# First Mamba unit prepared over three bank pairs, and final norms and the transformer's first loads inside the last unit

## What was changed

- First unit: its preparation has an order of its own (FIRST), over three pairs of banks: PAIR and those of Y and U. The weights of the context's projection are loaded first, and the diagonals are built before the squares. The block that loaded the identity is gone.
- The silu of z moves from step 30 of the unit before to step 1 of the unit itself.
- Softplus is reckoned in another way: ScalarE gets two more passes per pair of channel tiles (into DTX), VectorE four passes instead of five. Its two halves have semaphores of their own (s_dt, s_dt2); the first unit's second half runs between its first scans.
- Final norms of three sequences run in the last unit (LAST_AT), the fourth after it.
- W and VEC of the transformer's first layer are loaded by `prefetch` at the start of the last unit. W shares its memory (ARENA) with WA, XPAD, ALOG and BCF. ONES is loaded once.

```diff
-SILU_X, SILU_Z = 21, 30
+SILU_X, SILU_Z = 21, 1
+FIRST = [("ms", 0, 0), ("xz", 0, 1), ("xz", 1, 2), ("xz", 2, 0), ("xz", 3, 1), ("cv", 0, 2), ("cv", 1, 0), ("cv", 2, 1),
+         ("cv", 3, 2), ("xz", 4, 0), ("xz", 5, 1), ("xp", 0, 2), ("dt", 0, 0), ("dt", 1, 1), ("xz", 6, 0), ("dt", 2, 1),
+         ("dt", 3, 0), ("xz", 7, 1)]
+LAST_AT = {12: ("fn", 0), 17: ("fn", 1), 22: ("fn", 2)}
...
+        PAIRS = [PAIR[:, :, :]] + [ps[:, 0:1024].rearrange("p (a n) -> p a n", a=2) for ps in (Y, U)]
...
             def _(sp):
+                sp.dma_start(ZS[:, 0:2 * 2 * D], pre_w).then_inc(s_prew, 16)
+                sp.dma_start(XS[:, 0:2 * NB * NPRE], ctx_t).then_inc(s_prew, 16)
                 sp.dma_start(ONES[:, :], ones).then_inc(s_const, 16)
+                sp.dma_start(IDENT[:, :], ident).then_inc(s_ident, 16)
...
+                    if not prep:
+                        sp.wait_ge(s_sp, START + NU * (KI // KD))
+                        sp.wait_ge(s_nega, START + NU)
+                        sp.wait_ge(s_dt2, START + NU)
+                        prefetch(sp)
                     for j in range(NBB, NJ):
                         load_state(n, j)
...
             def _(pe):
-                pe.wait_ge(s_const, 32)
-                pe.wait_ge(s_h, 64)
+                pe.wait_ge(s_prew, 32)
...
+                        elif first_free(done[0]):
+                            pe.wait_ge(s_free, START + first_free(done[0]))
...
-                                act.activation(LG[:, two, :], E[:, two, :], ACT.Ln, bias=SHRC[:, 0:1],
-                                               scale=SHRINK).then_inc(s_sp, 1)
-                            if i == KI - 1:
+                                act.activation(LG[:, two, :], E[:, two, :], ACT.Ln, bias=SHRC[:, 0:1], scale=SHRINK)
+                                sq = DTX[:, bass.ds(off + (i - 1) * T, KD * T)].rearrange("p (c t) -> p c t", c=KD)
+                                own(act.activation(sq, E[:, two, :], ACT.Relu, bias=EDGC[:, 0:1], scale=-1.0))
+                                act.activation(sq, sq, ACT.Square, bias=EDGC[:, 1:2], scale=-HALF_ROOT).then_inc(s_sp, 1)
+                            if i == (KI - 1 if scan else 0):
...
                         if not part_two:
-                            own(dve.tensor_scalar(part, e, EDGE, -0.5, ALU.min, ALU.mult))
-                            own(dve.scalar_tensor_tensor(out=part, in0=part, scalar=1.0, in1=part, op0=ALU.add, op1=ALU.mult))
+                            own(dve.scalar_tensor_tensor(out=dt, in0=ln, scalar=0.0, in1=dt, op0=ALU.max, op1=ALU.add))
+                            own(dve.scalar_tensor_tensor(out=dt, in0=e, scalar=EDGE, in1=dt, op0=ALU.min, op1=ALU.add))
                         else:
-                            own(dve.scalar_tensor_tensor(out=dt, in0=part, scalar=-2.0, in1=dt, op0=ALU.mult, op1=ALU.add))
-                            own(dve.scalar_tensor_tensor(out=dt, in0=ln, scalar=0.0, in1=dt, op0=ALU.max, op1=ALU.add))
+                            own(dve.tensor_tensor(DT[:, bass.ds(o, KD * T)], DT[:, bass.ds(o, KD * T)],
+                                                  DTX[:, bass.ds(o, KD * T)], ALU.subtract))
                             own(dve.tensor_tensor(DTX[:, bass.ds(o, KD * T)], DT[:, bass.ds(o, KD * T)],
                                                   XS[:, bass.ds(o, KD * T)], ALU.mult))
-                            if k:
-                                dve.sem_inc(s_dt, 1)
+                            dve.sem_inc(s_dt2 if k else s_dt, 1)
...
+                        if n == 0 and j in (1, 2):
+                            softplus(0, KD, j == 2)
...
+                        if scan and not prep and j - 1 in LAST_AT:
+                            final_scale(LAST_AT[j - 1][1])
...
+        def prefetch(sp):
+
+            load_vec(sp, VEC, a["vecs"], s_vec, 0)
+            sp.dma_start(ARENA[:, :].rearrange("p (n c) -> p n c", n=NP),
+                         a["pair_w"][0:NP, :, :].rearrange("n p c -> p n c")).then_inc(s_w, 16)
```

More of the change, by code:

```diff
@@ L75, with first_free, window_uses, slot_uses @@
 END_AT = {6: ("O", 0), 8: ("O", 1)}
-SILU_X, SILU_Z = 21, 30
+SILU_X, SILU_Z = 21, 1
 SOFTPLUS = {27: (0, False), 28: (0, True), 30: (KD, False), 31: (KD, True)}
 NBB = 4
[L82 to L88, removed]
+FIRST = [("ms", 0, 0), ("xz", 0, 1), ("xz", 1, 2), ("xz", 2, 0), ("xz", 3, 1), ("cv", 0, 2), ("cv", 1, 0), ("cv", 2, 1),
+         ("cv", 3, 2), ("xz", 4, 0), ("xz", 5, 1), ("xp", 0, 2), ("dt", 0, 0), ("dt", 1, 1), ("xz", 6, 0), ("dt", 2, 1),
+         ("dt", 3, 0), ("xz", 7, 1)]
+def first_free(i):
+    return max([k + 1 for k in range(i) if FIRST[k][2] == FIRST[i][2]], default=0)
+def window_uses(scan, prep, end):
+    if not scan and prep:
+        return [u[:2] for u in FIRST]
+    return [u for j in range(NJ) for u in slot_uses(j, scan, prep, end)]
+def slot_uses(j, scan, prep, end):
+    return [at[j] for at, on in ((PREP_AT, prep), (END_AT, end), (LAST_AT, scan and not prep)) if on and j in at]
+LAST_AT = {12: ("fn", 0), 17: ("fn", 1), 22: ("fn", 2)}
 N_PREP = len(PREP_AT)
 N_END = len(END_AT)
+N_LAST = len(LAST_AT)
 def before(n, prep, end):
[L97 to L102, removed]
+    return prep * min(n + 1, NU) + end * max(n - 1, 0) + (N_LAST if n == NU else 0)
+def mamba_stack(nc, hT, IDENT, ONES, ARENA, prefetch, ident, wa, wb, x_t, ctx_t, pre_w, ones, fin_norm):
     ctx = ExitStack()
@@ L291, in _, with final_mean @@
                     mm.then_inc(s_pmm, 1)
+                pe.wait_ge(s_const, 32)
+                pe.wait_ge(s_ident, 16)
+                pe.wait_ge(s_h, 32)
+                def final_mean(b):
+                    pe.wait_ge(s_sq, START + NU + b + 1)
+                    for k in range(KD):
+                        for a in range(2):
+                            mm = pe.matmul(PAIR[:, a, 0:256], ONES[:, :], HN[:, k, a * 256:(a + 1) * 256],
+                                           start=(k == 0), stop=(k == KD - 1))
+                    mm.then_inc(s_full, 1)
                 w_in = WA[:, A_IN:A_XP].rearrange("p (k m) -> p k m", k=KD)
@@ L376, in project @@
                         mm.then_inc(s_full, 1)
+                    if not scan and prep:
+                        for kind, i, _ in FIRST:
+                            prep_step(kind, i)
+                        return
                     for j in range(NJ):
@@ L380, in body @@
                             add_up(NJ - 2 + j, n - 1)
-                        for kind, i in slot_uses(j, prep, end):
+                        for kind, i in slot_uses(j, scan, prep, end):
                             if kind == "O":
                                 project(i)
+                            elif kind == "fn":
+                                use("fn", i)
+                                final_mean(i)
                             else:
@@ L388, in _, with final_squares, final_rstd, diagonals @@
                 windows(body)
[L390 to L396, removed]
+                pe.wait_ge(s_free, START + ALL)
+                final_mean(NB - 1)
             @block.scalar
             def _(act):
+                def final_squares(b):
+                    act.wait_ge(s_tail, START + NU - NB + b + 1)
+                    act.activation(HN[:, :, 0:S0], hT[:, :, b * T + NPRE:(b + 1) * T], ACT.Square).then_inc(s_sq, 1)
+                def final_rstd(b, use):
+                    act.wait_ge(s_full, use)
+                    if b:
+                        act.wait_ge(s_fin, START + b)
+                    act.activation(RSTD[:, 0:S0].rearrange("p (a n) -> p a n", a=2), PAIR[:, :, 0:256], ACT.Ln,
+                                   bias=EPSC[:, 0:1]).then_inc(s_free, 1)
+                    act.wait_ge(s_free, use)
+                    act.activation(RSTD[:, 0:S0], RSTD[:, 0:S0], ACT.Exp, scale=-0.5).then_inc(s_rstd, 1)
+                def diagonals(nxt, h):
+                    if h == 0:
+                        act.wait_ge(s_wa, 16 * nxt + 16)
+                    for c in range(h * HK, h * HK + HK):
+                        for j in range(DC):
+                            w = A_CONV + c * DC + j
+                            act.activation(DG[:, c, j, :], IDENT[:, :], ACT.Copy, scale=WA[:, w:w + 1])
+                        ins = act.activation(DD[:, nxt // NB % 2, c, :], IDENT[:, :], ACT.Copy,
+                                             scale=DV[:, nxt // NB, c:c + 1])
+                    if h:
+                        ins.then_inc(s_dg, 1)
                 act.preload_act_table_set("silu_and_others")
@@ L426, in own, with pair @@
                             act.wait_ge(s_ac, START + nxt * k0 + step[0])
+                    at = [0]
                     def full(kind, i):
-                        act.wait_ge(s_full, START + base + uses.index((kind, i)) + 1)
+                        at[0] = uses.index((kind, i))
+                        act.wait_ge(s_full, START + base + at[0] + 1)
+                    def pair():
```

(54 more changed lines are left out.)

163 lines of the change are left out of this document (76 added, 87 removed).

## What the kernel has to compute

```python
def mamba_block(x, ip_w, cw, cb, xp_w, dtp_w, dtp_b, A_log, Dp, op_w):   # DI = 512, DS = 16
    xi, z = jnp.split(jnp.einsum('bsd,ed->bse', x, ip_w), 2, axis=-1)
    ...
    xi = jax.nn.silu(conv.transpose(0, 2, 1))
    xdbl = jnp.einsum('bse,fe->bsf', xi, xp_w)
    dt, Bm, Cm = jnp.split(xdbl, [DR_, DR_ + DS_], axis=-1)
    dt = jax.nn.softplus(jnp.einsum('bsr,er->bse', dt, dtp_w) + dtp_b)
    A = -jnp.exp(A_log)
    dA = jnp.exp(dt[..., None] * A)
    dBu = dt[..., None] * Bm[:, :, None, :] * xi[..., None]
    ...
        h = da * h + dbu
        return (h, jnp.einsum('bes,bs->be', h, c))
    ...
    y = (ys.transpose(1, 0, 2) + xi * Dp) * jax.nn.silu(z)
    return jnp.einsum('bse,de->bsd', y, op_w)

p = jax.nn.silu(prepend_cond @ pre_w1) @ pre_w2
h = jnp.concatenate([p, x], axis=1)
for l in range(L_):
    h = h + mamba_block(rmsnorm(h, norm_w[l]), ...)
h = rmsnorm(h, final_norm_w)
return h[:, P_:, :]                                   # then three transformer layers
```

## Baseline

| | |
|---|---|
| time, median of 3 (lowest to highest) | 5450.53 us (5450.38 to 5451.68) |
| the profiled execution: its time, its span | 5452.39 us, 5450.6 us |
| busy over the span: PE, DVE, ACT, POOL | 90%, 73%, 42%, 48% |
| L638 DVE scan, 512 times | 1307.2 us, 2553 ns each, idle before 22.9 us |
| L630 DVE drive, 512 times | 701.1 us, 1369 ns each, idle before 49.5 us |
| L515 ACT decay, 1024 times | 718.7 us, 763 ns each |
| first scan starts | 117.12 us |
| final norms, first square to last scaling | 2463.16 to 2493.75 us |
| transformer's first VectorE instruction | 2497.29 us |
| load of W: 3072 KB, issue to landing (median) | 10.4 us |

### Profiler output for the unedited kernel

The page is one execution under the profiler, slowest core; times in us unless marked ns, Lnnn a source line. Parts: engine busy times, 40 slices in busy tenths (PEclk is TensorE's granted clock), DMA queues, the critical chain, the costliest instruction groups (busy, mean ns, idle before and its releaser), DMA issues.

```text
span 5450.6 us, 53833 instructions
## 1 busy us (share of the span) xinstructions
PE 4907.3 (90%) x18976; PEld 2672.2 (49%) x18976; DVE 3964.5 (73%) x3886; ACT 2298.4 (42%) x4022; POOL 2608.0 (48%) x1334
## 2 busy tenths in 40 slices
PE   5889888888888888876999889999999999999999
PEld 3455555555555555533555444555544445555444
DVE  2999999999999999993777662766656246665641
ACT  3555554555555555533434333433333233333321
POOL 0555555555555555563777311766610036665000
PEclk8999999999999999987999999999999999999999
DMA  2334444434443444331000110000010000001000
GB/s 79 138 138 146 148 146 142 145 141 145 143 142 140 145 141 146 134 130 36 1 1 1 39 39 0 1 1 1 1 47 32 8 1 1 1 1 47 1 1 16
DMA packets 94440, 376.70 MB, mean 69 GB/s; under 512 B 13024, under 2 KB 14432, under 8 KB 91232
## 3 DMA queue, kind: packets, MB, share of 16 engines
q1 hardware_dynamic: 94176, 373.26, 19.5%
HBM read 369.94 MB, written 3.28 MB: 68 GB/s over the span
## 4 chain that ended last, share of the span: by engine, by line
PE 45%; DVE 5%; ACT 1%; issue 1%; POOL 1%; DMA 0%; SPq 0%; DVEq 0%; ACTq 0%
PE PS L1061 6%; PE PS L1085 6%; PE PS L1071 6%; PE PS L1040 6%; PE PS L1247 5%; PE PS L1258 3%; PE PS L1049 3%; PE PS L1095 3%; PE PS L1207 2%; PE PS L1171 1%; PE PS L1159 1%; DVE PA L1589 1%; DVE CST L1587 1%; POOL PA L1004 1%; PE PS L1027 1%
## 5 line engine op out<-in xcount | busy, mean ns | idle before, releaser
L571 POOL TENSOR_TENSOR UH<-UH,BC 128x1152 f32<-128x1152 f32 x512 | 1343.8, 2625 | 1094.8 <-DVE U L630 1094.8
L1004 POOL TENSOR_SCALAR PA<-PA,INV 128x512 f32<-128x512 f32 x768 | 1189.9, 1567 | 600.9 <-DVE INV L1503 600.8
L356 PE MATMUL Y<-UH,ident_sb 128*128 128x512 f32 (+1 forms) x3072 | 1173.8, 527 | 223.7 <-POOL UH L571 169.0
L638 DVE TENSOR_TENSOR_SCAN UH<-DA,U 128x1152 f32<-128x1152 f32 x512 | 1307.2, 2553 | 22.9 <-ACT DA L515 5.5
L356 PEld LDWEIGHTS Y<-UH,ident_sb 128*128 128x128 f32 x3072 | 591.9, 203 | 843.3 <-issue 571.0
L515 ACT ACTIVATE DA<-DT,NEGA 128x575 f32<-128x575 f32 x1024 | 718.7, 763 | 329.3 <-DVEq L622 234.9
L1318 ACT ACTIVATE PA<-PS,NMX 128x512 f32<-128x512 f32 x768 | 518.9, 683 | 725.7 <-DVE NMX L1497 554.8
L630 DVE TENSOR_TENSOR U<-DTX,BC 128x1152 f32<-128x1152 f32 x512 | 701.1, 1369 | 49.5 <-DVEq L622 4.2
L1512 DVE COPY VP<-PS 128x512 f32<-128x512 f32 x768 | 495.1, 686 | 281.2 <-PE PS L1071 259.1
L1497 DVE TENSOR_REDUCE NMX<-PS 128x2 f32<-128x1024 f32 x384 | 452.5, 1219 | 50.1 <-PE PS L1061 49.9
L1071 PEld LDWEIGHTS PS<-ident_sb,PA 128*128 128x128 f32 x3072 | 352.5, 142 | 241.3 <-issue 195.2
(11 more groups left out here) (133 smaller groups left out, 5347.7 us busy)
## 6 DMA issues: line engine op xcount, KB each, us to landing
BC<-bc_rows SPq DMA_DIRECT2D x512, 576.0 KB, 3.7
WA<-mamba_a SPq DMA_DIRECT2D x16, 1421.0 KB, 7.4
W<-pair_w SPq DMA_DIRECT2D x6, 3072.0 KB, 10.4
WB<-mamba_b SPq DMA_DIRECT2D x16, 514.0 KB, 5.1
VP<-ff_w SPq DMA_DIRECT2D x2, 3072.0 KB
WO<-out_w SPq DMA_DIRECT2D x4, 1024.0 KB
stream<-x_t SPq DMA_DIRECT2D x2, 1024.0 KB, 6.9
VP<-ff_w SPq DMA_DIRECT2D x2, 1024.0 KB
```

The lines of the kernel that those rows point to most:

```text
L356: mm = pe.matmul(Y[:, a:b], IDENT[:, :], UH[:, SLOT[j], a:b], start=(s == 0), stop=(s == DS - 1), skip_group_check=True)
L571: pool.tensor_tensor(h, h, BC[:, j % NBB, 1, :].unsqueeze(1).broadcast_to([P, HK, T]), ALU.mult).then_inc(s_hc, 1)
L638: dve.tensor_tensor_scan(UH[:, SLOT[j], :], DA[:, j % NDA, :], U[:, 0:HC], 0.0, ALU.mult, ALU.add).then_inc(s_scan, 1)
L1004: pool.tensor_scalar(PR[:, n % 3, j, :], PR[:, n % 3, j, :], INV[:, n % 4, j:j + 1], None, ALU.mult).then_inc(s_ps, 1)
```

## A guess before measuring

VectorE was taken to bound the Mamba units, serial chains the first preparation and final norms, TensorE the transformer. Start 26, units 27 and end 25 sum to 78 us, so 5372 us; range 5352 to 5392 us.

## On the chip

Faster: a run takes 1.2% less time than it did.

The changed kernel takes 5388.61 us (median of 4 runs, 5376.58 to 5389.05) against 5450.45 us (median of 4, 5447.68 to 5451.68): ratio 0.9882, interval 0.9865 to 0.9899, 62 us less.

The account below looks back on a forecast made before the run.

Parts of the forecast that it names:

- The two ends: Start of the kernel up to the first scan, net 26 us saved, and its end, net 25 us saved.
- Start, forecast 32 us: First scan near 85 us instead of 117.12: 32 us, less 5.7 us for the second softplus half; net 26 us.
- waits for the one bank pair: First unit's preparation: three bank pairs remove waits like the 0.78 us one, some 8 us in all.
- the context loaded last: Start: first weights asked for first and no identity block, so the first squares come about 10 us sooner.
- the second softplus half, the last z projections and their silu: Start: these leave the path to the first scan, which waited 5.54 us for its decay; counted at 14 us.
- Units, forecast 27 us: Units: VectorE loses one pass per channel pair, 0.9 us with its gap; two pairs in 15 units give 27 us.
- End, forecast 29.4 us: Behind the last gate: three final norms leave (23.4 us), about 6 us go before the transformer's first scaling.
- worst case: Strongest other side: decays delayed 70 us, state rows held up 10 us by the 3 MB load; 5452 us, slower 0.01.
- The way in which it could have been slower: Units: four new ScalarE passes delay the decays in full, 4.6 us in each of 15 units (70 us); slower 0.01.

## Afterwards

### Why the prediction was right, and where its sizes were off

The forecast was 5372 us, the time 5388.6: inside the range, 3.4 us from its slow end, with the sum of the savings too large (78 us against 62). The two ends came as forecast; the units gave half.

- **Main cause of the gain: the two ends.** The first scan starts 33.6 us earlier (83.6 us instead of 117.1) and the stretch behind the last gate is 29.9 us shorter, together 63.5 us of the 64.1 between the profiled spans. From the first scan to the last gate the kernel before takes 2332.7 us and the changed one 2332.1: what the cheaper softplus saves there is used up by the work that was moved in. Counted as the forecast counts, with the second softplus half charged to the start and the scalings to the end, the start gave 27.7 us (forecast 26), the end 23.6 (25) and the units 12.9 (27); for this the first unit's own saving is taken as 2.0 us, from the new softplus alone in the kernel before (143.6 us instead of 145.6).
- **Start, forecast 32 us: right in sum by luck, wrong in its parts.** The prediction put 8 us on waits for the one bank pair. In the trace of the kernel before, TensorE's 15 waits for ScalarE to free it add up to 15.2 us, and with a single pair put back the first scan came 18.2 us later: 13.7 us more of such waits, and 5.5 us more for the same matmuls, as TensorE's mean granted clock fell from 0.89 to 0.81. With the context loaded last again it came 11.5 us later, forecast 10. Against this, with the old softplus put back it came 3.2 us earlier: two more ScalarE passes stand on the way to the first scan, which the prediction had counted for the units only. For the second softplus half, the last z projections and their silu, forecast at 14 us, about 7 are left by difference; they were not tried alone.
- **Units, forecast 27 us (in each of 15 units two passes of 0.9 us less on VectorE, all other engines taken to have slack): the term that was mis-sized.** Units 1 to 14 gave 10.9 us where 25.2 had been counted for them. First, VectorE saved 1.47 us a unit, not 1.8. The pass that was dropped had followed a scan and showed 0.88 us, but behind a scan the pass that took its place now shows 1.48 us instead of 1.36; and the first half of softplus, which had ended without a signal, now ends in an instruction for one, so that the next drive starts 1.57 us behind its last pass and not 1.39. These rows add up to 1.4 us a unit. Second, of the 20.5 us that VectorE saved there (1.47 us in 14 units), 9.6 came back, 8.6 of them as waits at the gate of the unit's first half, where VectorE takes a sum from TensorE (12.4 us in place of 3.8). TensorE is busy without a gap from 20 us into a unit to this gate, and what a lower clock at the unit's start costs it is not made up. With one projection moved behind the gate the waits were gone and the kernel took 5373.3 us. The prediction said that TensorE had slack in the units; over a whole unit it has, ahead of the gate it has none.
- **Lower clock at the unit's start: half open.** The new softplus alone, in the kernel before, already brought 10.8 us of such waits. Why the clock 10 to 20 us into a unit then falls to 0.60 in some units and 0.74 in others, where it had been 0.83 or 1.00 in all but one, wasn't settled. A shorter unit is not enough to say: with both signals put on the passes themselves the units were shorter by another 9.4 us in sum, and the waits stayed at 12.6 us. The silu of z, which the change moved to the start of the unit, is not it: put back, it left clock and waits nearly as they were (0.60 to 0.75, 10.8 us).
- **End, forecast 29.4 us behind the last gate, measured 29.9, right in both parts.** The final norms behind the last unit took 6.5 us instead of 30.6 (24.1 less, forecast 23.4), and from the transformer's first VectorE instruction to its first scaling 10.0 us passed instead of 15.6 (5.6 less, forecast 6). With all norms after the last unit again the profiled span was 13.7 us longer, in a version whose norms overlap by 1.7 us each. In the last unit the scalings cost VectorE about 3.5 us; a wait of 3.1 us for state rows queued behind the 3 MB of weights came on top, which the prediction had named only as part of its worst case, at 10 us. The early loads themselves were worth nothing in sum: moved to the transformer's begin, the span was 5386.3 us against 5386.5. With the weights loaded in four parts between the state rows the wait was gone and the last unit took 3.0 us less.
- **The way in which it could have been slower** (four new ScalarE passes that delay the decays by 4.6 us a unit) did not come about: they delayed no decay in the units (the scan's idle time before it is 21.7 us in all, 22.9 before).

### What to carry to other kernels

Before time is taken from the engine that bounds a loop, look for the step at which it meets another engine, and read that engine's busy time in the stretch ahead of this step, not over the whole loop: 2 us of TensorE's work in each unit, moved behind the meeting point, were worth 15 us here, and 5 us of the units in the kernel before, where VectorE was slower. With one buffer between two engines add up all the waits that the trace shows (15.2 us here, where 8 had been counted), and look at the granted clock of the engine that waits. A large load put ahead of a steady stream of smaller ones on the same queue holds these up, and a signal belongs on the instruction that ends the work, not into one behind it.

### What the runs showed of the hardware

The transformer's first layer had two lengths for the same instructions. In the 602.9 us behind its last gate the changed kernel got as far at a mean granted clock of 0.94 as the version with the context loaded last in 589.6 us at 0.96. From the transformer's first scaling to the end, eleven of the 14 profiled runs took 2936.8 to 2940.2 us and three 2924.6 to 2926.0, one of these being the kernel before with one projection moved in the units: so the two lengths don't come from the edits at the transformer's begin. A stretch of the changed kernel, and the same stretch of the version with the silu of z put back, whose last gates lie 0.65 us apart:

```profile
2825.00:2845.00 20.00, 18.24 (x98) 9.42 (x97) 15.20 (x24) 6.37 (x17) 14.51 (x10) 0.83 0.00 1
2834.30:2841.10 6.80, 6.80 (x26) 3.18 (x24) 4.21 (x6) 2.89 (x8) 6.28 (x5) 0.50 0.00 1
```

```profile
2825.00:2845.00 20.00, 18.24 (x116) 9.47 (x115) 16.36 (x27) 8.96 (x25) 17.08 (x12) 1.00 0.00 1
```

With the same busy time TensorE got 98 matmuls through instead of 116, as the granted clock stood at the lower of its two levels (1.2 and 2.4 GHz) from 2834.3 to 2841.1 us, which the second row shows. In both versions TensorE had been idle for 1.76 us in this stretch, up to 2832.76 us in the one and 2828.57 us in the other; only in the first did the clock fall behind it. The two lengths differ by 11.5 us of the kernel, which fits the one run of 5376.6 us among those of 5388; that this is the cause of that run too was not shown, as that run has no profile here. The Trainium skill, "TensorE: Matmul & The Clock Gate", section "HAM oscillation — how this bites in real kernels", puts such falls down to TensorE's idle time between its matmuls; the start of the units agrees (clock 0.60 behind a stretch with 4.70 of 10 us busy), but in the transformer the same idle 1.76 us stand in the version whose clock did not fall, so the idle time alone doesn't explain it.

A signal on a VectorE pass cost nothing that the trace shows (the next pass starts 1.28 us behind the start of a pass of 1.36 us), while the same signal as an instruction behind a wait for the pass cost 0.30 us. Behind a scan, a VectorE pass of 128x1152 elements showed 1.48 us, elsewhere 1.36. The Trainium skill, "VectorE: DVE Perf Modes", section "The DRAIN you can't avoid", says that a semaphore after each operation costs nothing extra; our runs agree for a signal on the pass, and the separate instruction is a case that it doesn't cover.
